# The last head of a gated delta rule: identity products in TensorE's waits, half of a scaling on ScalarE, and the next normalisation inside the stage

## The edit

Four things. (1) In the last head TensorE gets 16 identity products before `level4_m` and 26 before `turn_core`. (2) VectorE scales only the first value head of the last core by 1/rms; ScalarE scales the second. (3) The normalisation after the stage is moved into it: VectorE takes the statistics of a pair of tiles behind the next pair's addition, and TensorE and ScalarE run `norm_turn` and `norm_copy` at the end of their programs, TensorE after 20 identity products. (4) `normalise` is no longer called between this stage and the mixture of experts. For all heads, the last small operation of `gate_core` counts a semaphore of its own, on which VectorE then waits.

```diff
@@ tensor: turn_core
-                    pe.wait_ge(core_gated, 2 * h + v + 1)
+                    if h == H - 1 and v:
+                        pe.wait_ge(core_scaled, 1)
+                    else:
+                        pe.wait_ge(core_gated, 2 * h + v + 1)
@@ tensor: the loop over heads
                     if front:
                         project(n, 2)
+                    if h == H - 1:
+                        keep_running(pe, c, 7, 16)
                     if this:
                         level4_m(h, 0)
...
                     if ahead:
                         project(m, 0)
+                    if h == H - 1:
+                        keep_running(pe, c, 7, 26)
                     if this:
                         turn_core(h, 0)
                         turn_core(h, 1)
...
                     if this:
                         project_out(h)
+                pe.wait_ge(added, 4 * H)
+                keep_running(pe, c, 7, 20)
+                norm_turn(pe, last_norm)
@@ scalar
+                def scale_last_core():
+                    act.wait_ge(rms_ready, H)
+                    for t in range(TILES):
+                        ins = act.activation(core[:, 1, t, :], core[:, 1, t, :], ACT.Copy, scale=rms_r[:, 1, t:t + 1])
+                    ins.then_inc(core_scaled, 1)
...
+                    if h == H - 1:
+                        scale_last_core()
                     if this:
                         copy_core(h, 0)
                         copy_core(h, 1)
...
+                norm_copy(act, last_norm)
@@ vector: gate_core
-                    own(dve.scalar_tensor_tensor(out=rms_r[:, :, :], in0=rms_r[:, :, :], scalar=DK ** -0.5,
-                                                 in1=rnorm[:, par, Q, :].unsqueeze(1).to_broadcast(wide),
-                                                 op0=ALU.mult, op1=ALU.mult))
-                    for v in range(2):
+                    dve.scalar_tensor_tensor(out=rms_r[:, :, :], in0=rms_r[:, :, :], scalar=DK ** -0.5,
+                                             in1=rnorm[:, par, Q, :].unsqueeze(1).to_broadcast(wide),
+                                             op0=ALU.mult, op1=ALU.mult).then_inc(rms_ready, 1)
+                    dve.wait_ge(rms_ready, h + 1)
+                    for v in range(1 if h == H - 1 else 2):
@@ vector
+                def last_stats(q):
+                    dve.wait_ge(added, 4 * (H - 1) + q + 1)
+                    for t in (2 * q, 2 * q + 1):
+                        ins = norm_stats(dve, last_norm, t)
+                    return ins
...
                         for q in range(1, 4):
                             add_out(h, q)
+                            if h == H - 1:
+                                last_stats(q - 1)
+                own(last_stats(SEQS - 1))
+                norm_rstd(dve, own, last_norm)
+                norm_apply(dve, last_norm)
@@ build
-            lambda: (normalise(nc, c), mixture_of_experts(nc, c, expert_gu, expert_down, normed_rows, sums[1], out)),
+            lambda: (mixture_of_experts(nc, c, expert_gu, expert_down, normed_rows, sums[1], out)),
```

More of the change, by code:

```diff
@@ L182, with __init__ @@
 class LayerNorm:
-    def __init__(self, nc, c, ctx, affine, normed, shift_ready, act_normed, turned, copied):
+    def __init__(self, nc, c, ctx, affine, normed, shift_ready, act_normed, turned, copied, prefix=""):
         def sb(name, shape):
-            return ctx.enter_context(nc.sbuf_tensor(f"norm_{name}_{c.part}", shape, F32))
+            return ctx.enter_context(nc.sbuf_tensor(f"{prefix}norm_{name}_{c.part}", shape, F32))
         self.c, self.affine = c, affine
@@ L1366, in gated_delta @@
                    "w1_ready", "z1_done", "qs_ready", "qs_scaled", "o1_ready", "core_done", "core_squared", "core_gated",
-                   "core_turned", "core_copied", "out_ready", "added") as (
+                   "core_turned", "core_copied", "out_ready", "added", "rms_ready", "core_scaled",
+                   "last_normed", "last_shift_ready", "last_act_normed", "last_turned", "last_copied") as (
                 block, own_dve, tile_normed, shift_ready, act_normed, pair_turned, all_copied, initialised,
@@ L1379, in gated_delta @@
                 w1_ready, z1_done, qs_ready, qs_scaled, o1_ready, core_done, core_squared, core_gated,
-                core_turned, core_copied, out_ready, added):
+                core_turned, core_copied, out_ready, added, rms_ready, core_scaled,
+                last_normed, last_shift_ready, last_act_normed, last_turned, last_copied):
             norm = LayerNorm(nc, c, ctx, False, tile_normed, shift_ready, act_normed, pair_turned, all_copied)
+            last_norm = LayerNorm(nc, c, ctx, False, last_normed, last_shift_ready, last_act_normed, last_turned, last_copied,
+                                  "last_")
             @block.sync
```

## What the kernel has to compute

```python
core = ...                                   # the delta rule's result, per value head [tokens, 128]
var = jnp.mean(core * core, axis=-1, keepdims=True)
core = core * jax.lax.rsqrt(var + EPS) * norm_weight * jax.nn.silu(z)
attn = core.reshape(Bb, Ss, VAL_DIM) @ W_out

x = x + attn
x = x + _L1_ffn_ref(_layernorm(x, axis=-1), ...)   # mixture of experts
...
def _layernorm(x, axis=-1, eps=1e-05):
    m = jnp.mean(x, axis=axis, keepdims=True)
    v = jnp.var(x, axis=axis, keepdims=True)
    return (x - m) / jnp.sqrt(v + eps)
```

## Where the time went without the edit

| what | before |
| --- | --- |
| median of 3 runs (lowest to highest) | 1636.03 us (1634.34 to 1637.94) |
| the profiled execution's own time / its span | 1626.02 us / 1624.2 us |
| granted TensorE clock, mean of the span | 0.963 |
| busy PE / PEld / DVE / ACT / POOL | 1474.0 / 1096.8 / 1122.9 / 903.9 / 308.9 us |
| last head: last output product of the head before it to the last addition of its own | 1444.2 to 1501.9 us |
| stage of the normalisation, to the first product of the next stage | 1501.9 to 1513.1 us |

### One profiled run, no edit

The page is one execution under the profiler, slowest core; times in us unless marked ns, Lnnn a source line. Parts: engine busy times, 40 slices in busy tenths (PEclk is TensorE's granted clock), DMA queues, the critical chain, the costliest instruction groups (busy, mean ns, idle before and its releaser), DMA issues. The chain is left out here.

```text
span 1624.2 us, 35578 instructions
## 1 busy us (share of the span) xinstructions
PE 1474.0 (91%) x13960; PEld 1096.8 (68%) x13960; DVE 1122.9 (69%) x2680; ACT 903.9 (56%) x2562; POOL 308.9 (19%) x182
## 2 busy tenths in 40 slices
PE   7789878979876999999999999999999999976987
PEld 6654463457863687677677677777677777766776
DVE  4557554746239698887888788887888888854642
ACT  2128725842443568567567567667567667644233
POOL 1026534721621110110110110110110110110064
PEclk9899999999988999999999999999999999988898
DMA  8000000004751212211211211221221220210456
GB/s 295 1 1 1 1 1 1 1 1 147 172 107 49 60 19 62 67 24 57 66 26 54 67 38 43 66 54 27 67 54 27 67 59 21 54 28 1 133 156 133
DMA packets 164114, 93.67 MB, mean 58 GB/s; under 512 B 110676, under 2 KB 156117, under 8 KB 161645
## 3 DMA queue, kind: packets, MB, share of 16 engines
q1 hardware_dynamic: 157805, 83.02, 18.4%
q0 software_dynamic: 6144, 8.39, 3.1%
HBM read 72.89 MB, written 18.48 MB: 56 GB/s over the span
## 5 line engine op out<-in xcount | busy, mean ns | idle before, releaser
L2011 DVE SCALAR_TENSOR_TENSOR gd_fm<-banks,gd_taps,gd_fm 128x1020 f32<-128x1020 f32 (+2 forms) x192 | 244.0, 1272 | 13.3 <-ACT gd_fm L1756 8.8
L1464 PE MATMUL banks<-normed_t,weights 128*128 128x512 f32 x512 | 238.5, 605 | 4.6 <-issue 2.0
L1987 POOL TENSOR_TENSOR gd_att_t<-gd_gram_q,gd_decay 128x1024 f32<-128x1024 f32 x32 | 75.0, 2366 | 859.6 <-DVE gd_sol L2134 859.6
L1464 PEld LDWEIGHTS banks<-normed_t,weights 128*128 128x128 f32 x512 | 94.6, 192 | 97.2 <-issue 91.6
L345 PE MATMUL banks<-weights,normed_t 128*128 128x256 f32 (+2 forms) x704 | 152.4, 374 | 5.3 <-PEq L107 4.1
L345 PEld LDWEIGHTS banks<-weights,normed_t 128*128 128x128 f32 x704 | 131.3, 202 | 21.7 <-issue 5.0
L1756 ACT ACTIVATE gd_fm<-banks,gd_taps 128x1024 f32<-128x1024 f32 x64 | 71.3, 1113 | 104.2 <-PE banks L1464 103.8
L889 ACT ACTIVATE soft_probs<-banks,soft_shift 128x128 f32<-128x128 f32 (+1 forms) x256 | 104.2, 437 | 33.9 <-DVE soft_shift L815 33.8
L1537 PE MATMUL banks<-gd_w_out_head,gd_spare 128*128 128x256 f32 x512 | 115.4, 384 | 2.6 <-ACT gd_spare L1861 2.6
L1761 ACT ACTIVATE gd_fm<-gd_fm 128x1024 f32<-128x1024 f32 x64 | 66.5, 1073 | 89.5 <-DVE gd_fm L2011 89.5
L1537 PEld LDWEIGHTS banks<-gd_w_out_head,gd_spare 128*128 128x128 f32 x512 | 98.7, 193 | 22.8 <-issue 9.9
(11 more groups left out here) (291 smaller groups left out, 3392.4 us busy)
## 6 DMA issues: line engine op xcount, KB each, us to landing
gd_decay<-decay_rows SPq DMA_DIRECT2D x16, 1024.0 KB, 5.1
moe_w_gu<-in_expert_gu SPq DMA_DIRECT2D x32, 352.0 KB
weights<-in_qkvz SPq DMA_DIRECT2D x16, 512.0 KB, 3.7
moe_w_down<-in_expert_down SPq DMA_DIRECT2D x32, 176.0 KB
token_sums<-consts SPq DMA_DIRECT2D x4, 1152.0 KB
moe_summed<-token_sums SPq DMA_DIRECT2D x16, 256.0 KB, 4.9
weights<-in_qkvz SPq DMA_DIRECT2D x16, 256.0 KB, 5.8
gd_w_out_head<-in_w_out SPq DMA_DIRECT2D x16, 256.0 KB, 5.3
```

Source lines behind the costliest of these rows:

```text
L1464: ins = pe.matmul(ps[:, projected(h, b) + n, :], w_qkv[:, kk, b * P:(b + 1) * P], c.normed_t[:, kk, n * 512:(n + 1) * 512], start=(kk == 0 ...
L1987: pool.tensor_tensor(att[:, v, :, :], gram_q[:, :, :], decay[:, v, :, :], ALU.mult).then_inc(att_ready, 1)
L2011: ins = dve.scalar_tensor_tensor(out=to[:, :, back:], in0=by_seq(projected(h, b))[:, :, 0:SEQ_LEN - back], scalar=taps[:, h, b, TAPS - 1 - ...
```

## Expected

In the last head nothing fills TensorE's waits, so VectorE's chain, TensorE's turns and the output projection in sequence bound the end. Terms of 3.8, 2.5 and 0.5 us sum to 6.8: 1636.0 to about 1629 us, range 1625.3 to 1632.6.

## Timing with the edit

New time over old: 0.9955, so close to no change.

| what | before | after |
| --- | --- | --- |
| median (executions) | 1635.87 us (20) | 1627.95 us (20) |
| ratio, 95% interval | | 0.9955, 0.9942 to 0.9968 |
| profiled execution's own time / span | 1626.02 / 1624.2 us | 1627.18 / 1625.4 us |
| first small operation of the 1/rms chain to end of the last addition | 19.21 us | 15.49 us |
| start of the last addition to the router's first product | 11.87 us | 9.75 us |

The ratio means 7.4 us less (0.0045 x 1635.87), 5.2 to 9.5 us by its interval. The two profiled executions differ by nearly as much in parts which the change does not touch (the last head begins about 6.4 us later in the second), so the spans are not compared; stretches between the same two instructions are.

A forecast was written before the change was run, and what follows sets the result against it.

The forecast's parts named there:

- The output: Last head's turns and output: full clock saves 2.2 us in the products, output starts about 1.6 us earlier; together 3.8 us.
- the first term: The gain in the last head's output, from full clock and an earlier start: 3.8 us.
- The normalisation: After the last head: statistics moved into VectorE's gaps and no stage boundary save 2.9 us, about 0.4 us given back: 2.5 us.
- The products ahead of level 4: Last head, wait for solved blocks: 16 identity products give full clock to products behind it; at best 0.9 us, counted 0.5 us.
- The way to the other side: Last head: clock falls anyway, 26 products take 12 us, turns start about 4 us later, near 1637.5 us; chance of slower 0.03.

## Looking back

### Why the prediction was right

The main cause of the measured 7.4 us is the last head's output, which ran at full clock: from the first of VectorE's small operations for 1/rms to the end of the last addition it took 15.49 us instead of 19.21, 3.72 us less. With the 26 identity products ahead of the turns taken out of the changed kernel, and nothing else, it took 1631.97 us instead of 1627.95. The second cause is the normalisation inside the stage, 2.1 us; with it as a stage of its own again the kernel took 1631.64 us. Together the two stretches are 5.8 us shorter, and from the first operation for 1/rms to the end of the program the profile is 5.9 us shorter (135.6 us instead of 141.5). The rest up to 7.4 us is within the interval of 5.2 to 9.5 us and is not pinned to an instruction.

**The output, forecast at 3.8 us, measured 3.72 us.** The forecast priced the 32 output products at 7.07 us instead of 9.28 and let the output start 1.6 us earlier; measured were 7.15 us and 1.58 us (7.62 us after the first operation for 1/rms instead of 9.20). The sum was right. The clock has the larger part of it: the kernel before with 34 identity products ahead of the turns as its only change kept a granted clock of 1.00 and took 16.05 us for the stretch, 3.16 us less than without them. The remaining 0.56 us is what ScalarE's half of the scaling is worth at full clock.

The forecast's account of who holds the clock was not complete: it took the 26 identity products as enough. In the kernel before with these products alone the clock fell during the second group of turns, the stretch was 18.72 us, and the whole time did not fall (ratio 1.0014, 0.9988 to 1.0041). The profile of the changed kernel with VectorE scaling both halves showed the same, 18.71 us. Without the 26 products but with ScalarE's share the turns were slow again (3.67 us) and the stretch 17.07 us. With both it was 15.48 to 15.49 us in three profiles of three. The pause between the last identity product and the output was 6.8 to 6.9 us where VectorE scaled everything behind 26 products, 5.7 us with ScalarE's share and 4.4 us with 34 products; in these profiles the clock survived the two shorter pauses and not the longest. That the length of the pause decides is argued from these single profiles and not shown: over its ten executions the changed kernel with VectorE scaling both halves had a mean granted clock of 0.9640, hardly below the 0.9646 of the whole change. If ScalarE's share is what carried the clock, the first term came out through a part of the change that the forecast had counted only for its own time, and that was luck; how often the clock falls in executions that were not profiled stays open.

The Trainium skill, "TensorE: Matmul & The Clock Gate", section "A second HAM failure mode: psum-queue depth-cycling", states of a bf16 kernel with products of 512 columns, which cycles through PSUM banks, that TensorE idles briefly between groups of products often enough for the clock to swing between its two levels. These traces agree in part: in two profiles the clock fell though no idle time between the start of the identity products and the fall was above 2.26 us, but in three others it held over an idle time as long, and a clock that swings again and again is not seen there.

**The normalisation, forecast at 2.5 us, measured 2.05 to 2.12 us.** Direction and mechanism were right, and the mis-sized term is the work left behind the last addition: the forecast counted the statistics of one pair (0.7 us), but the program leaves those of two, 1.40 us, because it takes each pair's statistics behind the next pair's addition. The 20 identity products, counted with a loss of 0.4 us, cost next to nothing: the first turn began 0.50 us after VectorE began to normalise (1509.43 to 1509.93 us), 0.46 us before the change. So 2.9 us less 0.7 us is what the term should have been. With the normalisation as a stage of its own again, the stretch from the start of the last addition to the first product of the router was 11.80 us against 9.75 us.

**The products ahead of level 4, forecast at 0.5 us, measured none.** The step that failed is that 16 identity products in the wait for the solved blocks would give full clock to the work behind it. They ended 3.54 us before that work went on at 1457.67 us; the clock was still at 1.00 there, but fell 0.4 us later, at about 1458.1 us, ahead of the 2.10 us in which TensorE stands idle again for the second transfers. From the first product behind those transfers to the first operation for 1/rms it took 28.40 us, 28.42 before the change and 28.42 in the changed kernel without these products. Whether more products, up to the work itself, would have carried the clock was not run.

**The way to the other side did not come.** That the clock would fall while the 26 products ran and so stretch them to 12 us was seen in no profile; they took 5.97 us in all five that have them. In two of the five the clock fell 4 us after they had ended.

The router's products were 1.4 us shorter in the profile after the change, and that was no term of the forecast. From their start to the product after them it was 4.46 to 5.24 us in the four profiles with the normalisation inside the stage, and 6.62, 6.79, 6.82 and 3.87 us in the four with it as a stage of its own. Whether the change moves them, or only the place where the clock falls, stays open.

### What to carry to other kernels

Look in the trace at the granted clock of the work behind a wait, not of the wait. Here no gain showed from 16 identity products that ended 3.54 us before the work went on. The 26 that ended 2.26 us before the turns gained 3.7 us together with a shorter scaling; in the two profiles taken without the shorter scaling the clock fell behind them. The 34 that ended 0.47 us before the turns held it by themselves in the one profile taken. So a stretch made shorter on another engine may decide whether the clock lasts, and be worth more than its own 0.56 us; that is a thing to test and not a rule. Effects of 2 to 4 us in 1630 are read from stretches between the same two instructions and from the mean clock of many executions, since the whole times scatter by more: the 20 of the kernel before lie between 1628.31 and 1643.11 us.

### What the runs showed of the hardware

The clock fell with no idle time above 2.26 us ahead of it: in two profiles it fell during the second group of turns, after 26 identity products without a break (5.97 us), 2.26 us idle, eight turns and 0.47 us idle, and then the output took 9.1 to 9.2 us instead of 7.1. Where it falls and rises differs from one execution to the next. In six profiles it took 28.4 us from the first product behind the second transfers to the first operation for 1/rms. In the changed kernel without the 26 products the clock fell once more there, from about 1476.3 to 1483.1 us, and it took 30.83 us; in the kernel before with 26 products alone the clock stayed at the lower level from about 1464.1 to 1481.2 us, and it took 29.79 us. In the first of these two the clock rose just before the output; before the change it rose 4.3 us into it.

The transfers that bring back the solved blocks released TensorE for the second time 10.07 to 10.81 us after the start of the last addition of the head before, a scatter of 0.7 us over eight profiles: 10.16 to 10.81 us in the four with the 16 identity products, 10.07 to 10.62 us in the four without them.
